# A receptance product in three f32r passes, and its mix made in place

**Profiler page.** How to read it: one execution, slowest core, us unless ns; L and a number is a source line. 1 busy time by engine, 2 the same in 40 slices (tenths; PEclk the granted TensorE clock), 3 DMA queues, 4 the chain that set the end, 5 groups by cost and what they waited for, 6 DMA issues and landing times.

```text
span 1159.4 us, 19493 instructions
## 1 busy us (share of the span) xinstructions
PE 1060.0 (91%) x5152; PEld 839.0 (72%) x5153; DVE 877.5 (76%) x1988; ACT 629.0 (54%) x1085; POOL 360.2 (31%) x403
## 2 busy tenths in 40 slices
PE   5559999999999999999998798989889999999997
PEld 5247787776777767767775567667769888888886
DVE  4788888989889888898898968786416666666664
ACT  1538484775857758568583557648234334334332
POOL 2134213011000100010000446364316556555553
PEclk9969999999999999999998899999899999999999
DMA  9334231101101011010110101050143233333220
GB/s 321 114 120 133 93 98 47 56 1 55 37 17 54 0 54 54 0 54 17 37 55 0 44 12 55 1 164 20 62 153 92 94 96 96 98 98 93 90 74 15
DMA packets 60055, 80.44 MB, mean 69 GB/s; under 512 B 7775, under 2 KB 47328, under 8 KB 60003
## 3 DMA queue, kind: packets, MB, share of 16 engines
q1 hardware_dynamic: 48658, 54.69, 14.6%
q0 software_dynamic: 11360, 25.32, 7.3%
HBM read 56.78 MB, written 26.49 MB: 72 GB/s over the span
## 4 chain that ended last, share of the span: by engine, by line
PE 58%; DVE 13%; ACT 12%; issue 10%; POOL 4%; DMA 1%; SPq 0%; DVEq 0%; ACTq 0%; POOLq 0%
PE psKV L869 13%; PE psM L937 12%; PE psM L809 10%; PE psM L948 5%; PE psR L948 5%; DVE arena L1268 3%; ACT arena L594 3%; PE psM L821 2%; ACT arena L598 2%; POOL sorted_list L401 2%; PE psT L774 2%; PE psT L927 2%; PE psR L730 1%; PE psM L839 1%; PE psM L846 1%
## 5 line engine op out<-in xcount | busy, mean ns | idle before, releaser
L869 PE MATMUL psKV<-arena 128*128 128x256 f32 x1024 | 237.6, 387 | 3.0 <-ACT arena L598 1.4
L869 PEld LDWEIGHTS psKV<-arena 128*128 128x128 f32 x1024 | 195.2, 194 | 42.8 <-issue 14.8
L809 PE MATMUL psM<-arena 128*128 128x512 f32 x384 | 174.4, 601 | 6.6 <-DVE arena L1268 5.6
L408 POOL TENSOR_SCALAR lnw<-mv 128x4 f32<-128x4 f32 x32 | 11.6, 361 | 496.6 <-DVE mv L1249 496.3
L937 PE MATMUL psM<-arena 128*128 128x128 f32 x1152 | 144.2, 279 | 0.1
L937 PEld LDWEIGHTS psM<-arena 128*128 128x128 f32 x1152 | 135.7, 193 | 4.1 <-issue 1.8
L684 ACT ACTIVATE arena<-arena,info_t 128x256 f32<-128x256 f32 x72 | 43.2, 600 | 169.1 <-DVE info_t L1469 169.1
L809 PEld LDWEIGHTS psM<-arena 128*128 128x128 f32 x384 | 70.7, 192 | 87.9 <-issue 86.3
L460 POOL DMA_INDIRECT out_dram<-arena,out_idx x72 | 88.4, 1228 | 97.6 <-DVE row_idx L1464 83.8
L508 ACT ACTIVATE arena<-s_ring,cf 128x256 f32 (+1 forms) x128 | 66.3, 590 | 79.0 <-POOL cf L413 79.0
L1268 DVE SCALAR_TENSOR_TENSOR arena<-arena,vecs 128x512 f32<-128x512 f32 x160 | 108.7, 746 | 0.0
(11 more groups left out here) (191 smaller groups left out, 2012.7 us busy)
## 6 DMA issues: line engine op xcount, KB each, us to landing
desk<-in_x SPq DMA_DIRECT2D x16, 512.0 KB, 4.9
arena<-in_x SPq DMA_DIRECT2D x16, 512.0 KB, 3.6
desk<-in_xT SPq DMA_DIRECT2D x16, 512.0 KB, 4.7
xs_rows<-arena SPq DMA_DIRECT2D x16, 512.0 KB, 3.0
xs_rows<-s_ring SPq DMA_DIRECT2D x16, 512.0 KB, 3.0
desk<-in_W SPq DMA_DIRECT2D x8, 512.0 KB, 7.9
arena<-in_W SPq DMA_DIRECT2D x8, 512.0 KB, 7.9
out_dram<-arena,out_idx POOLq DMA_INDIRECT x72, 2.8
```

The lines of the kernel that those rows point to most:

```text
L809: ins = pe.matmul(psM[:, u % 3, :], w[:, k, c * P:(c + 1) * P], mixA[:, m, k, :], start=(k == 0), stop=(k == CH - 1))
L869: ins = pe.matmul(psKV[:, j // 2, (j % 2) * C:(j % 2 + 1) * C], kf2[:, h, j * P:(j + 1) * P], wfv[:, h, :], start=(h == 0), stop=(h == HC ...
```

**Starting point.**

- median of three runs (lowest, highest): 1156.54 us (1156.45, 1160.71)
- the profiled execution, its span: 1161.18 us, 1159.4 us
- busy share PE, DVE, ACT, POOL: 91%, 76%, 54%, 31%
- mean granted TensorE clock: 0.975
- receptance L857, f32 128x256: 256 records, 64.5 us busy, 24.5 us idle before them
- hidden product L839, L841, f32r 128x512: 256 records each, 408 and 393 ns
- low part of the key's mix L1287, DVE, 128x512: 685 ns each
- exponentials L566, ACT, 128x1024: 1.04 us each
- ACT's idle time before the first relu of the round at 534 us: 1.32 us, ended by PE's L846

**Task.**

```python
xn = _layernorm(x)
...
h2 = _ln(x, ln2_w, ln2_b)
xx2 = _time_shift(h2)
xk2 = h2 * cmk + xx2 * (1 - cmk)
xr2 = h2 * cmr + xx2 * (1 - cmr)
kf = jnp.square(jax.nn.relu(einsum('btc,hc->bth', xk2, Wfk)))     # 256 -> 1024
kv = einsum('bth,ch->btc', kf, Wfv)                               # 1024 -> 256
rkv = jax.nn.sigmoid(einsum('btc,oc->bto', xr2, Wfr)) * kv        # 256 -> 256
s = x + rkv
...
out = x + s * silu(moe(xn))
```

**Patch.** The mix for the receptance (`dmix * cmr + shifted hT`) is written over `dmix` itself. ACT copies it into an f32r tile (`mixr_hi`), and DVE subtracts that from it into a second one (`mixr_lo`); the weights `wfr` are split once in the same way. The receptance then has three f32r matmuls where it had one f32 matmul. ACT's copy stands after its exponentials at the end of a round, DVE's subtraction at the end of `mix2`. To make room `qb` takes the place of the projected keys, and `x_in` and `wfr` are moved.

```diff
+        mixr_hi, mixr_lo = (sb(n, [P, CH, SEQ], F32R) for n in ("mixr_hi", "mixr_lo"))
+        wfr_hi, wfr_lo = (sb(n, [P, CH, C], F32R) for n in ("wfr_hi", "wfr_lo"))
...
-        qb = [part(SEQ) for _ in range(CH)]
+        qb = [kvs[:, 0, c, :] for c in range(CH)]
...
+            def split_mix_r(b):
+
+                wait_run(act, S["mixr_full"], b + 1)
+                act.activation(mixr_hi[:], dmix, ACT.Copy).then_inc(S["mixr_hi_done"], 1)
...
                 if ahead:
                     exps(b + 1)
+                split_mix_r(b)
...
             act.wait_ge(S["weights_in"], 16 * 4)
+            act.activation(wfr_hi[:], wfr, ACT.Copy).then_inc(S["wfk_hi_done"], 1)
             act.activation(wfk_hi[:], wfk, ACT.Copy).then_inc(S["wfk_hi_done"], 1)
...
                     for j in (2 * u, 2 * u + 1):
+                        dst, n = psM[:, (HC + u) % 3, (j % 2) * C:(j % 2 + 1) * C], slice(j * P, (j + 1) * P)
                         for k in range(CH):
-                            ins = pe.matmul(psM[:, (HC + u) % 3, (j % 2) * C:(j % 2 + 1) * C],
-                                            mixB_r[:, k, j * P:(j + 1) * P], wfr[:, k, :],
-                                            start=(k == 0), stop=(k == CH - 1))
+                            pe.matmul(dst, mixr_hi[:, k, n], wfr_hi[:, k, :], start=(k == 0), stop=False)
+                            pe.matmul(dst, mixr_hi[:, k, n], wfr_lo[:, k, :], start=False, stop=False)
+                            ins = pe.matmul(dst, mixr_lo[:, k, n], wfr_hi[:, k, :], start=False, stop=(k == CH - 1))
                     ins.then_inc(S["fr_done"], 1)
...
-                v.wait_ge(S["wfk_hi_done"], 1)
+                v.wait_ge(S["wfk_hi_done"], 2)
+                v.tensor_tensor(wfr_lo[:], wfr, wfr_hi[:].bitcast(F32), ALU.subtract)
                 v.tensor_tensor(wfk_lo[:], wfk, wfk_hi[:].bitcast(F32), ALU.subtract).then_inc(S["halved"], 1)
...
             def mix2(b):
-                mix(b, "h2_ready", "mix2_step", [(kx, "cmk", "mixk_done"), (mixB_r, "cmr", "mixr2_done")])
+                mix(b, "h2_ready", "mix2_step", [(kx, "cmk", "mixk_done"), (dmix, "cmr", "mixr_full")])
                 for c in range(CH):
                     v.wait_ge(S["mixk_hi"], CH * b + (c + 1))
                     ins = v.tensor_tensor(mix_lo[:, c], kx[:, c], mix_hi[:, c].bitcast(F32), ALU.subtract)
                 ins.then_inc(S["mix2_done"], 1)
+                wait_run(v, S["mixr_hi_done"], b + 1)
+                v.tensor_tensor(mixr_lo[:], dmix, mixr_hi[:].bitcast(F32), ALU.subtract).then_inc(S["mixr2_done"], 1)
```

More of the change, by code:

```diff
@@ L126, in rwkv_times_moe @@
         mix_hi, mix_lo = (sb(n, [P, CH, SEQ], F32R) for n in ("mix_hi", "mix_lo"))
+        mixr_hi, mixr_lo = (sb(n, [P, CH, SEQ], F32R) for n in ("mixr_hi", "mixr_lo"))
+        wfr_hi, wfr_lo = (sb(n, [P, CH, C], F32R) for n in ("wfr_hi", "wfr_lo"))
         wfk_hi, wfk_lo = (sb(n, [P, CH, HID], F32R) for n in ("wfk_hi", "wfk_lo"))
-        ARENA = 30217
+        ARENA = 26632
         arena = sb("arena", [P, ARENA])
@@ L152, in rwkv_times_moe @@
         hn = part(J * C).rearrange("p (j c) -> p j c", j=J)
+        x_in = part(J * C).rearrange("p (j c) -> p j c", j=J)
         moe_end = at[0]
-        x_in = part(J * C).rearrange("p (j c) -> p j c", j=J)
-        mixB_r = part(CH * SEQ).rearrange("p (c t) -> p c t", c=CH)
         kf2 = part(HC * SEQ).rearrange("p (h t) -> p h t", h=HC)
         sigf = part(J * C)
-        wk, wv, wr, wo, wfr = (part(CH * C).rearrange("p (k n) -> p k n", k=CH) for _ in range(5))
+        wk, wv, wr, wo = (part(CH * C).rearrange("p (k n) -> p k n", k=CH) for _ in range(4))
         wfk = kf2.rearrange("p h t -> p (h t)")[:, 0:CH * HID].rearrange("p (k n) -> p k n", k=CH)
+        wfr = kf2.rearrange("p h t -> p (h t)")[:, CH * HID:CH * HID + CH * C].rearrange("p (k n) -> p k n", k=CH)
         wfv = part(HC * C).rearrange("p (k n) -> p k n", k=HC)
@@ L222, in rwkv_times_moe @@
         state_done log_done gap_done past_done now_done
-        x2_done ln2_step ln2_stats cf2_ready hn2_ready tr2_done h2_ready mix2_step mixk_done mixk_hi wfk_hi_done mix2_done mixr2_done
+        x2_done ln2_step ln2_stats cf2_ready hn2_ready tr2_done h2_ready mix2_step mixk_done mixk_hi mixr_full mixr_hi_done wfk_hi_done mix2_done mixr2_done
         kf_done relu_done sq_done fr_done sigf_done kv_done s_done s_mult rstd1_step rstd2_step
```

**Estimate beforehand.** The prediction took a round as a loop through all engines, with the delayed scan setting the cost. Bit, list, softmax and selection rounds and the start summed to 20 us, taken as 17: 1173.5 us, range 1162 to 1182.

**Outcome.** Change in run time: +2.3%.

The kernel became slower: 1186.92 us median (1185.53 to 1189.11, 4 runs), beside 1158.62 us for the kernel before in the same set of runs. The ratio is 1.0228, with a 95% interval of 1.0203 to 1.0253. The profiled execution took 1189.11 us, its span 1187.3 us (before: 1161.18 and 1159.4).

The account below looks back on a forecast made before the run.

Parts of the forecast that it names:

- The main cause: End of the second mix: DVE's subtraction of about 1.25 us waits for ACT's copy and stands ahead of the state scan.
- PE's saving reaches nothing: Receptance on PE: 2.9 to 3.1 us instead of 3.45 a round, without gain, as PE waits for ACT's relu and squares.
- The copy: ACT's added 1024-wide copy of 1.04 us, claimed to fit into ACT's wait of 1.32 us before the first relu.
- The scan's delay: DVE's state scan, claimed to start later by copy plus subtraction, about 2.2 us.
- a bit round: Round of the bit search: 0.75 us of DVE's waiting given back, 1.5 us passed on; seven rounds give 10 to 11 us.
- The softmax and selection rounds: Cost claimed for the softmax and selection rounds: about 2 to 3 us added.
- The start: First rounds and the splitting of the weights: about 1 us added.
- the term for the three rounds that write GpSimd's list: Chain from the scan through the embedding to GpSimd's list: each round pays all 2.2 us, 6 to 7 us.
- The last step: Whole kernel: 17 us taken instead of the sum of 20, since some delay may fall on waits elsewhere.
- The rival that had been named: PE binds in rounds where over 90% busy; half a microsecond less in each of 16 rounds, 1149 us; chance of faster 0.06.

**Why the prediction was right in its direction and too low.**

Predicted were 1173.5 us, 1162 to 1182, and slower with a chance of 0.84. Measured were 1186.9 us, above the top of that range: 28.3 us over the kernel before, where 17 had been forecast and the terms had summed to 20.

The main cause is the one that was named: DVE's subtraction waits for ACT's copy and stands ahead of the state scan. It is shown by moving that one instruction behind the scan, with every other part of the change kept: 1163.9 us, 6.6 us over the kernel before instead of 28.3. With the splits left in place and the receptance as an f32 product again the kernel took 1186.7 us, so the three passes are not what makes the cost. With the three passes and no split of the mix it took 1161.9 us, 0.3% over the kernel before (0.1 to 0.5%): alone they cost a little.

- The forecast that PE's saving reaches nothing held. The passes start 0.12 us apart, 12 of them take 1.67 us instead of 1.97, and the wait for the relu in the middle grew from 1.52 to 1.84 us. With the passes alone a round of the bit search took 47.5 to 48.0 us (47.5 before).
- The copy was said to fit into ACT's wait, and it did: 0.37 of 1.32 us of the wait is left.
- The scan's delay was put at about 2.2 us. It is 2.22 us in a bit round and 2.09 us in a list round. By the trace about half is the longer wait (2.17 us for the copy instead of 1.10 for the exponentials) and half the subtraction; no run took one of the two away alone.
- For a bit round 1.5 us were forecast, because 0.75 us of waiting would be given back: 1.38 us were measured, 9.5 us in the seven rounds against 10 to 11. The softmax and selection rounds made 3.1 us against 2 to 3. The start, put at 1 us, was 1.3 us longer in the trace, but two kernels with the same start were 4 us faster there than the kernel before (174.5 and 174.7 us against 178.8), so its term is not shown.
- The step that failed is the term for the three rounds that write GpSimd's list, "so they pay all 2.2 us, 6 to 7 us": the three intervals that end in rounds 12 to 14 paid 2.8, 6.0 and 4.5 us, 13.3 in all. The 2.8 us of the first interval were not taken apart. In the other two, two further delays hung on the scan's. With DVE's idle time ahead of its addition of ACT's logarithms gone (1.87 us before), GpSimd's first list transfer ran beside DVE's work and took 2.50 us instead of 1.09; that DVE's work made it longer is read from the times alone. And PE, whose own work did not move with the scan, waited 4.95 us ahead of the transposes instead of 1.50; the granted clock fell to 0.50, and the transposes and the product behind them took 2.5 us more. Keeping PE busy in that wait brought the interval to round 13 from 54.2 to 51.1 us in the profiled run, with the clock at 1.00; the timed runs do not show that gain (1183.5 us against 1186.9, inside their spread).
- The sum had no term for the clock. Besides the list rounds it cost 1.4 us in the interval to round 15, where the granted clock fell behind the receptance's wait of 2.1 us and the channel output took 8.60 us instead of 7.17. With the f32 product and the splits kept, that wait was 1.8 us and the channel output took 7.17; of four profiled kernels with the three passes, the clock fell there in two.
- The last step, taking 17 us instead of the 20 of the sum "since some delay may fall on waits elsewhere", was a guess against the rows. The waits that could take up delay had been counted already, and the delay bred new ones.

The rival that had been named, PE binding in its busiest rounds and the end at 1149 us, did not occur: with the passes alone none of the bit rounds was shorter than before.

**What to carry to other kernels.**

An instruction whose result is needed late should not stand in an engine's order ahead of one that starts a loop's chain, least of all when it waits for another engine: moving one subtraction of 1.2 us behind the scan took back 22 of 28 us here. When a delay is priced, look at what the waiting engines do meanwhile: a wait on PE that grows from 1.5 to 5 us costs more than its length, since the work behind it may run at half clock. And work taken from PE gains nothing where PE then waits for the engine that drains its banks: here the wait grew from 1.52 to 1.84 us, by as much as the product had become shorter.

**What the runs showed of the hardware.**

- The granted clock fell to 0.50 behind a wait of 4.95 us in a list round and stayed at 1.00 behind one of 1.50 us. It also fell in some bit rounds of the kernel after, behind the receptance's wait of about 1.8 us: in the round at 317 us the channel output took 5.08 us, in the one at 561 us 3.69. Both rounds lasted 48.9 us, since DVE's chain, not PE's, set their length: the fall cost nothing there. Four of the seven bit rounds of the kernel after had such a fall, two of those with the passes alone, none with the f32 product, before or with the splits, where the wait was about 1.5 us. The wait alone does not decide it: with the subtraction moved it was about 1.85 us and the clock fell in none.
- An f32r pass of 256 columns starts 0.12 us after the one before it, with a new weight load for each, where one of 512 columns takes 0.23 us.
- GpSimd's first list transfer of a round took 1.09 us while DVE idled. It took 2.50 us when it started at 719.27 beside two DVE operations that ended at 720.81, 0.96 us before it did; with the subtraction moved it took 1.29 us, beside a DVE operation for its first 0.32 us. These three times would fit a transfer whose about 0.96 us of work began when DVE's operations were over. No run took those operations away, and the first transfer of round 12 in the kernel before does not fit: it ran beside such operations to its end and took 1.38 us (rows below). The Trainium skill, "SBUF — State Buffer", section "Who interferes with whom", says that a DVE instruction with two SBUF inputs contends with a GpSimd instruction that reads SBUF; the trace agrees with 2.50 against 1.09 us, and its 1.38 us shows that such an overlap does not always cost as much.

```profile
650.55 1.29 DVE L1316 TENSOR_TENSOR arena<-arena 128x512 f32<-128x512 f32 x2
650.94 1.38 POOL L401 DMA_INDIRECT sorted_list<-info_cur,place_cur  x1 [34.63 <-DVE info_cur L1225]
...
651.76 1.22 DVE L1412 TENSOR_TENSOR s_ring<-arena,b_bc 128x1024 f32<-128x1024 f32 x1
```
